# The first cross-attention in another order, and one addition in five pairs of rounded weights made by GpSimd

**Profile.** How to read it: one execution, slowest core, us unless ns; L and a number is a source line. 1 busy time by engine, 2 the same in 40 slices (tenths; PEclk the granted TensorE clock), 3 DMA queues, 4 the chain that set the end, 5 groups by cost and what they waited for, 6 DMA issues and landing times.

```text
span 234.4 us, 3956 instructions; the slowest of 8 cores (229.7 to 234.4 us)
## 1 busy us (share of the span) xinstructions
PE 211.0 (90%) x1603; PEld 150.7 (64%) x1603; DVE 143.3 (61%) x324; ACT 95.2 (41%) x206; POOL 6.6 (3%) x13
## 2 busy tenths in 40 slices
PE   8667699797889799999999988999899999999994
PEld 8324686566888789988885565486653343877462
DVE  1315955656269999999998896776551135227400
ACT  3011153155683797697953353224312113012320
POOL 1000000131000000000000000000000010000000
PEclk9999999999799999999999999999999999999999
DMA  6999999999999999417053999999999999993000
GB/s 155 305 325 321 319 351 318 355 302 288 245 322 351 340 323 347 159 48 313 0 182 92 304 272 201 324 365 347 333 324 327 302 348 361 324 321 166 0 3 22
DMA packets 8462, 60.96 MB, mean 260 GB/s; under 512 B 1764, under 2 KB 2532, under 8 KB 5500
## 3 DMA queue, kind: packets, MB, share of 16 engines
q1 hardware_dynamic: 8364, 60.64, 79.8%
q10 hardware_dynamic: 80, 0.07, 0.1%
HBM read 60.57 MB, written 0.13 MB: 259 GB/s over the span
## 4 chain that ended last, share of the span: by engine, by line
PE 48%; DMA 34%; DVE 9%; SPq 4%; ACT 2%; issue 2%; DVEq 0%
PE ps L250 41%; DMA hBg<-in_hBg 13%; DMA wkr<-in_wkr 9%; DMA fw<-in_fgate 7%; DMA fsc<-in_fsc 5%; PE ps L373 4%; SPq L644 1%; DVE fw L485 1%; DVE fw_q L486 1%; DVE s_st L1340 1%; PE ps L790 1%; ACT Ex L1163 1%; PE ps L926 1%; SPq L595 1%; PE ps L302 0%
## 5 line engine op out<-in xcount | busy, mean ns | idle before, releaser
L250 PE MATMUL ps<-kv,ET 128*128 128x128 f32 x182 | 24.3, 282 | 0.0
L441 ACT COPY ET<-ps 128x512 f32<-128x512 f32 (+2 forms) x32 | 16.9, 537 | 15.9 <-PE ps L373 13.9
L250 PEld LDWEIGHTS ps<-kv,ET 128*128 128x128 f32 x182 | 23.2, 199 | 0.0
L485 DVE TENSOR_TENSOR fw<-fw,fr_m 128x1024 f32<-128x1024 f32 x17 | 20.8, 1225 | 0.6
L486 DVE TENSOR_TENSOR fw_q<-fw,fr_m 128x1024 bf16<-128x1024 f32 x17 | 20.8, 1225 | 0.6
L475 ACT ACTIVATE fr_m<-fw 128x1024 bf16<-128x1024 f32 x18 | 19.1, 1062 | 1.8 <-DMA fw<-in_fgate 1.8
L1163 ACT ACTIVATE Ex<-ps,s_st 128x804 f32<-128x804 f32 (+2 forms) x24 | 16.7, 707 | 6.7 <-DVE s_st L1343 6.6
L373 PE MATMUL ps<-head,Ex 128*128 128x128 f32 x104 | 16.9, 282 | 2.2 <-ACT ET L441 1.6
L1340 DVE TENSOR_REDUCE s_st<-ps 128x1 f32<-128x804 f32 (+2 forms) x24 | 15.7, 702 | 3.0 <-PE ps L250 2.9
L373 PEld LDWEIGHTS ps<-head,Ex 128*128 128x128 f32 x104 | 12.6, 144 | 5.2 <-issue 3.2
L250 PE MATMUL ps<-kvT_hi,qabs_hi 128*128 128x402 f32 (+1 forms) x32 | 12.4, 387 | 0.0
(11 more groups left out here) (249 smaller groups left out, 401.7 us busy)
## 6 DMA issues: line engine op xcount, KB each, us to landing
wq<-in_wq SPq DMA_DIRECT2D x4, 1024.0 KB, 16.5
wo<-in_wo SPq DMA_DIRECT2D x2, 2048.0 KB, 25.2
gwv<-in_gwv SPq DMA_DIRECT2D x2, 2048.0 KB, 20.2
gwk<-in_gwk SPq DMA_DIRECT2D x2, 2048.0 KB, 16.9
gwo<-in_gwo SPq DMA_DIRECT2D x2, 2048.0 KB, 26.9
kcq<-in_kcq SPq DMA_DIRECT2D x2, 1536.0 KB, 19.5
fw<-in_fgate SPq DMA_DIRECT2D x1, 3072.0 KB, 15.8
fw<-in_fup SPq DMA_DIRECT2D x1, 3072.0 KB, 22.6
```

The source lines that it names most:

```text
L250: return pe.matmul(o, lhsT, rhs, start=first, stop=last, skip_group_check=True)
L441: act.copy(ET[:, 4 * k:4 * k + w, :].rearrange("p j r -> p (j r)"), ps[:, 4 + n % 2, 0:w * P]).then_inc(S["et_ready"], 1)
L485: link(dve.tensor_tensor(pair_of(fw, d), pair_of(fw, d), mark, ALU.add))
```

**Starting point.**

- time, median of 3 runs (lowest to highest): 235.97 us (235.13 to 236.22)
- the profiled execution's own time: 236.22 us
- its span on the slowest core: 234.4 us (cores: 229.7 to 234.4)
- PE busy: 211.0 us, 90%
- VectorE (DVE) busy: 143.3 us, 61%
- ScalarE (ACT) busy: 95.2 us, 41%
- GpSimd (POOL) busy: 6.6 us, 3%
- DMA read: 60.57 MB, mean 260 GB/s

**Computes.**

```python
q_hk = (hidden_q @ Wq.T).reshape(Bv, Sv, H, K)
q_big = jnp.einsum('bshk,hkq->bshq', q_hk, w_kc_q)
q_big = _apply_rope(q_big, sin_q[None, :, None, :], cos_q[None, :, None, :])
kv_r = _apply_rope(kv_c, sin_k[None], cos_k[None])
q_r = jnp.einsum('bshq,hqr->bhsr', q_big, W_qr)
k_r = jnp.einsum('bld,hdr->bhlr', kv_r, W_kr)
attn = jax.nn.softmax(jnp.einsum('bhsr,bhlr->bhsl', q_r, k_r), axis=-1)
ctx_c = jnp.einsum('bhsl,bld->bhsd', attn, kv_r)
ctx_lat = jnp.einsum('bhsd,hkd->bhsk', ctx_c, w_kc_kv)
return ctx_lat.transpose(0, 2, 1, 3).reshape(Bv, Sv, H * K) @ Wo.T
```

**Modification.** It has these parts.

- Queries of pairs 0 to 3 get four PSUM banks in place of two, and pairs 2 and 3 buffers of their own (`qa_odd`, `qb_odd`), so that all four `q_big` come before the first `q_turn`.
- PE's list from `half_scores(1, 1)` to `half_scores(3, 1)` is in another order, with `mix(0, ...)` and `turn_probs(1, ...)` ahead of `q_abs(1)`; ScalarE's and VectorE's lists follow it, and some products use other banks.
- Loads are cut finer (`wq`, `kcq`, `fgate`, `fup`), and the first part of `fgate` is issued after the first queries rather than after the second; `fdown` comes before `aw`.
- Of the 18 pairs of blocks, 3 are rounded ahead of the maxima of pair 3 (before: 3, in steps of 1 and 2), then 2, 2, 2, 2 and 1 follow the maxima of pairs 3 to 7 (before: 2 each), and 5 are in the tail (before: 4).
- In five places two pairs of blocks are rounded by `round_pair`: GpSimd makes the addition of the second, VectorE the rest.

```diff
     qb = at("qb", [P, 2, DCQ], 150)
+    qa_odd, qb_odd = at("qa_odd", [P, 2, DCQ], 183.5), at("qb_odd", [P, 2, DCQ], 186.5)
+    rotated = lambda n: (qa_odd[:, n % 2], qb_odd[:, n % 2]) if n in (2, 3) else (qa[:, n % 2], qb[:, n % 2])
...
     S = {k: sem(k) for k in names}
-    wq_loaded = [sem(f"wq_loaded{i}") for i in range(4)]
-    kcq_loaded = [sem(f"kcq_loaded{i}") for i in range(2)]
+    wq_loaded = [sem(f"wq_loaded{i}") for i in range(NC + 2)]
+    kcq_loaded = [sem(f"kcq_loaded{i}") for i in range(3)]
...
     wo_loaded = [sem(f"wo_loaded{i}") for i in range(2)]
-    fw_loaded = [sem(f"fw_loaded{i}") for i in range(3)]
+    fw_loaded = [sem(f"fw_loaded{i}") for i in range(5)]
+    fw_part = {0: 0, 4: 1, NFD: 2, NFD + 3: 3, 2 * NFD: 4}
...
-    qb_bank = lambda n: (2 if n < 4 else 4) + n % 2
-    qrT_bank = lambda n: 4 + n % 2 if n < 4 else 7
+    qb_bank = lambda n: n if n < 4 else 4 + n % 2
+    qrT_bank = lambda n: 4 + n % 2 if n < 4 else 6
+    rank_bank = lambda hf: 6 + hf
+    et_bank = lambda n: 6 if n < 2 else 4 + n % 2
...
-        if n < 4:
+        if n == 1:
+            pe.wait_ge(S["et_ready"], 1)
+        elif n in (2, 3):
             pe.wait_ge(S["qb_used"], n + 5)
-        else:
+        elif n >= 4:
...
         for i, j in enumerate(et_blocks(k)):
-            ins = pe.transpose(ps[:, 4 + n % 2, i * P:(i + 1) * P], Ex[:, g % 2, j * P:(j + 1) * P], ident)
+            ins = pe.transpose(ps[:, et_bank(n), i * P:(i + 1) * P], Ex[:, g % 2, j * P:(j + 1) * P], ident)
...
         n = 4 * g + k
+        if n == 0:
+            pe.wait_ge(S["qrT_ready"], NP0)
...
         act.wait_ge(S["et_full"], n + 1)
-        act.copy(ET[:, 4 * k:4 * k + w, :].rearrange("p j r -> p (j r)"), ps[:, 4 + n % 2, 0:w * P]).then_inc(S["et_ready"], 1)
+        act.copy(ET[:, 4 * k:4 * k + w, :].rearrange("p j r -> p (j r)"), ps[:, et_bank(n), 0:w * P]).then_inc(S["et_ready"], 1)
...
+    R_LEAD, R_PAIR, R_TAIL, R_NET = 3, (0, 0, 2, 2, 2, 2, 1), 5, 1
+    assert R_LEAD + sum(R_PAIR) + R_TAIL + R_NET == 3 * NFD
...
             sized[0] += 1
-            if d % NFD == 0:
-                act.wait_ge(fw_loaded[d // NFD], 16)
+            if d in fw_part:
+                act.wait_ge(fw_loaded[fw_part[d]], 16)
...
+    shared = [R_LEAD + 2 * i + 1 for i in range(4)] + [3 * NFD - R_NET - R_TAIL + 1]
+
+    def round_pair(dve):
+
+        d = whole[0]
+        whole[0] += 2
+        mark, other = fr_m[d % NFS], fr_m[(d + 1) % NFS]
+        dve.wait_ge(S["fr_sized"], d + 2)
+        dve.tensor_scalar(other, other, RLEAST, RV, ALU.max, ALU.mult).then_inc(S["fr_marked"], 1)
+        link(dve.tensor_scalar(mark, mark, RLEAST, RV, ALU.max, ALU.mult))
+        link(dve.tensor_tensor(pair_of(fw, d), pair_of(fw, d), mark, ALU.add))
+        dve.tensor_tensor(fw_q[:, d // NFD, d % NFD, :], pair_of(fw, d), mark, ALU.subtract).then_inc(S["fr_whole"], 1)
+        d += 1
+        dve.wait_ge(S["fr_added"], shared.index(d) + 1)
+        dve.tensor_tensor(fw_q[:, d // NFD, d % NFD, :], pair_of(fw, d), other, ALU.subtract).then_inc(S["fr_whole"], 1)
...
-    R_LEAD, R_PAIR, R_TAIL, R_NET = 1, (0, 2, 2, 2, 2, 2, 2), 4, 1
-    assert R_LEAD + sum(R_PAIR) + R_TAIL + R_NET == 3 * NFD
...
         for hf in range(2):
-            for i in range(2):
-                sp.dma_start(wq[:, 2 * hf:2 * hf + 2, 2 * i:2 * i + 2], a["wq"][hf, i]).then_inc(wq_loaded[2 * hf + i], 16)
-            sp.dma_start(kcq[:, hf], a["kcq"][hf]).then_inc(kcq_loaded[hf], 16)
             if hf == 0:
+                for c in range(NC):
+                    sp.dma_start(wq[:, 0:2, c], a["wq"][0, c // 2][:, :, c % 2]).then_inc(wq_loaded[c], 16)
+                sp.dma_start(kcq[:, 0, 0:2], a["kcq"][0][:, 0:2]).then_inc(kcq_loaded[0], 16)
...
                 sp.dma_start(sinq, a["sinq"]).then_inc(S["tabq_loaded"], 16)
+                sp.dma_start(kcq[:, 0, 2:4], a["kcq"][0][:, 2:4]).then_inc(kcq_loaded[1], 16)
...
                 sp.dma_start(cosk, a["cosk"]).then_inc(S["tabk_loaded"], 16)
+            else:
+                for i in range(2):
+                    sp.dma_start(wq[:, 2:4, 2 * i:2 * i + 2], a["wq"][1, i]).then_inc(wq_loaded[NC + i], 16)
+                sp.dma_start(kcq[:, 1], a["kcq"][1]).then_inc(kcq_loaded[2], 16)
...
+        sp.wait_ge(S["q_full"], 1)
+        sp.dma_start(fw[:, 0, 0:8], a["fgate"][:, 0:8]).then_inc(fw_loaded[0], 16)
+        sp.wait_ge(S["q_full"], 2)
+        sp.dma_start(fw[:, 0, 8:NFQ], a["fgate"][:, 8:NFQ]).then_inc(fw_loaded[1], 16)
         sp.dma_start(kckv, a["kckv"]).then_inc(S["kckv_loaded"], 16)
-        sp.wait_ge(S["q_full"], 2)
-        sp.dma_start(fw[:, 0], a["fgate"]).then_inc(fw_loaded[0], 16)
+        sp.wait_ge(S["qb_full"], 4)
+        sp.dma_start(fw[:, 1, 0:6], a["fup"][:, 0:6]).then_inc(fw_loaded[2], 16)
...
         sp.wait_ge(S["qb_full"], NP0)
-        sp.dma_start(fw[:, 1], a["fup"]).then_inc(fw_loaded[1], 16)
+        sp.dma_start(fw[:, 1, 6:NFQ], a["fup"][:, 6:NFQ]).then_inc(fw_loaded[3], 16)
         sp.dma_start(wo[:, 4:8], a["wo"][:, 4:8]).then_inc(wo_loaded[1], 16)
-        sp.wait_ge(S["qabs_ready"], 2)
+        sp.wait_ge(S["qabs_full"], 2)
+        sp.dma_start(fw[:, 2], a["fdown"]).then_inc(fw_loaded[4], 16)
         sp.dma_start(aw, a["aw"]).then_inc(S["aw_loaded"], 16)
-        sp.dma_start(fw[:, 2], a["fdown"]).then_inc(fw_loaded[2], 16)
...
+        for n, d in enumerate(shared):
+            pool.wait_ge(S["fr_marked"], n + 1)
+            pool.tensor_tensor(pair_of(fw, d), pair_of(fw, d), fr_m[d % NFS], ALU.add).then_inc(S["fr_added"], 1)
...
             for c in chunks:
-                if c % 2 == 0:
-                    pe.wait_ge(wq_loaded[2 * hf + c // 2], 16)
                 if hf == 0:
+                    pe.wait_ge(wq_loaded[c], 16)
                     tokens(pe, 0, c)
+                elif c % 2 == 0:
+                    pe.wait_ge(wq_loaded[NC + c // 2], 16)
...
             hf, j = divmod(n, 4)
+            if n in (0, 2, 4):
+                pe.wait_ge(kcq_loaded[n // 2], 16)
             if j == 0:
-                pe.wait_ge(kcq_loaded[hf], 16)
                 pe.wait_ge(S["qT_ready"], hf + 1)
-            if j >= 2:
-                if hf:
-
-                    pe.wait_ge(S["et_ready"], j - 1)
-                else:
-                    pe.wait_ge(S["qb_used"], n - 1)
+            if n >= 6:
+                pe.wait_ge(S["qb_used"], n - 1)
...
                 if n == 4:
-                    pe.wait_ge(S["qabs_ready"], 1)
+                    pe.wait_ge(S["et_ready"], 2)
...
                 cols = slice(c * P, (c + 1) * P)
-                ins = pe.transpose(ps[:, qrT_bank(n), cols], qa[:, n % 2, cols], ident)
+                ins = pe.transpose(ps[:, qrT_bank(n), cols], rotated(n)[0][:, cols], ident)
                 if n < 4:
-                    ins = mm(pe, ps[:, qrT_bank(n), cols], qb[:, n % 2, cols], ident, False, True)
+                    ins = mm(pe, ps[:, qrT_bank(n), cols], rotated(n)[1][:, cols], ident, False, True)
...
                 if hf:
-                    pe.wait_ge(S["qrd_ready"], 1)
+                    pe.wait_ge(S["qabs_ready"], 1)
             for c in range(NQ):
-                ins = mm(pe, ps[:, 6, j * P:(j + 1) * P], wqr[:, hf, j, c].rearrange("p g r -> p (g r)"), qrT[:, j, c, :], c == 0, c == NQ - 1)
+                ins = mm(pe, ps[:, rank_bank(hf), j * P:(j + 1) * P], wqr[:, hf, j, c].rearrange("p g r -> p (g r)"), qrT[:, j, c, :], c == 0, c == NQ - 1)
...
         queries_turn(0)
-        q_big(0)
         for n in range(4):
-            if n + 1 < 4:
-                q_big(n + 1)
+            q_big(n)
+        for n in range(4):
...
         half_scores(pe, 1, 1)
+        turn_probs(pe, 0, 0)
...
         q_big(5)
-        turn_probs(pe, 0, 0)
+        turn_probs(pe, 0, 1)
+        half_scores(pe, 2, 0)
...
         q_turn(4)
+        q_big(7)
+        q_turn(5)
+        half_scores(pe, 2, 1)
         q_rank(4)
-        turn_probs(pe, 0, 1)
-        q_turn(5)
-        half_scores(pe, 2, 0)
-        q_big(7)
-        q_rank(5)
...
         turn_probs(pe, 0, 2)
+        q_rank(5)
+        q_turn(7)
...
         q_rank(6)
-        q_turn(7)
-        half_scores(pe, 2, 1)
         q_rank(7)
+        mix(pe, 0, 0)
+        turn_probs(pe, 1, 0)
+        mix(pe, 0, 1)
+        turn_probs(pe, 1, 1)
+        half_scores(pe, 3, 0)
+        mix(pe, 0, 2)
+        mix(pe, 0, 3)
         q_abs(1)
-        for g in range(1, NP0 - 1):
-            if g >= 2:
+        turn_probs(pe, 1, 2)
+        turn_probs(pe, 1, 3)
+        half_scores(pe, 3, 1)
+        for g in range(2, NP0 - 1):
+            if g >= 3:
                 half_scores(pe, g + 1, 0)
-                project(pe, g - 2)
+            project(pe, g - 2)
+            if g >= 3:
...
                 turn_probs(pe, g, k)
-            if g >= 2:
-                project_out(pe, g - 2)
+            project_out(pe, g - 2)
...
                 act.wait_ge(S["cleared"], 1)
```

(64 more changed lines are left out.)

**Effect.** The edit cost 0.85% of the run time.

The changed kernel is slower. Its median is 237.78 us over 14 runs, against 235.68 us for the kernel before, run as often on the same chip; the ratio is 1.0085, with a 95% interval of 1.0054 to 1.0115, so about 2 us. What the changed stretch gained was lost right behind it: PE ended the cross-attention earlier than before, then stood still, and worked on at a lower clock.

A forecast was written before the change was run, and what follows sets the result against it. VectorE's rounding, locked out during GpSimd's additions, was taken to become the limit: of PE's 8 us head start, 7 us over five pairs left about 4, near 232 us. It predicted 231.8 us, range 227.8 to 235.4.

The forecast's parts named there:

- PE gets ahead in the cross-attention: First cross-attention, 40 to 125 us: steady loop starts about 8 us earlier, 6.5 us of gaps and some 1.5 of slow clock.
- The first 40 us gain almost nothing: Start of the kernel: almost no gain, since the weights' arrival releases the work at 28.8 us.
- VectorE and GpSimd do not add at once: Shared pairs: VectorE's additions stand still while GpSimd adds, 232 us, chance 0.7; rival, both add at once, 228 us, 0.3.
- A shared pair costs VectorE 1.5 us more, 7 us over five: Five shared pairs of the rounding: GpSimd's 2.7 us addition replaces VectorE's 1.2, so each pair gets 1.5 us longer.
- VectorE ends near 121 us, 4 us earlier than before: Tail of the rounding: VectorE ends near 121 us, PE having arrived at 117; about 4 of the 8 us are left.
- Without the sharing VectorE is done well ahead of PE: Rounding in the cross-attention: VectorE starts earlier, with two or three pairs rounded where one was, so would finish before PE.
- All later work shifts with the stage: After the cross-attention: all later work is released by the stage's end and shifts with it, about 4 us.
- its only way to a slower kernel: Shared pairs: GpSimd's addition over 4 us with VectorE locked out, five pairs 14 us more, 239 us; slower had chance 0.08.

**Why the prediction was wrong.**

The prediction was 231.8 us, a gain of 4 us; the measured change is a loss of 2 us, 1.0085 (1.0054 to 1.0115). The main cause is the shared pair that stands first in the tail of the rounding: GpSimd makes one of its two additions, and it waits for two sizes from ScalarE where a pair of blocks by itself waits for one. VectorE stood still for 5.0 us before a tail of almost 15 us, 3.0 of them for the second size. PE, which had come 4.7 us earlier, waited 5.4 us for the layer norm, and the projection behind that wait ran in part at the lower clock, 2.0 us longer in the mean of the cores. With this one pair rounded by VectorE alone the kernel went from 1.0085 to 0.9915 of the time before.

- **PE gets ahead in the cross-attention. Right, but too large.** The prediction said 8 us: 6.5 us of gaps and 1.5 us of slow clock. PE lost most of its gaps (on the slowest cores, from 40.4 to 59.5 us, it was busy for 19.10 of 19.10 us where it had been for 14.87), and in the median of the cores the result, x, was ready 4.7 us earlier, or 5.9 us if the start, 1.2 us later, is taken out. The 8 us came from the slowest core's profile. Only that core had a granted clock of 0.91 from 59.5 to 78 us, the other seven had 1.00, so the 1.5 us were no property of the kernel; and its gap up to 59.5 us, 4.2 us, was 2.7 us on four of the others.
- **The first 40 us gain almost nothing. Wrong in sign.** They lost 1.2 us. The same bytes came later in smaller pieces (9438 packets over the kernel, before 8462, and 8750 with the first loads put back). With them put back the median core's span fell from 233.8 to 232.2 us, and the work that waits for the last of these weights began at 28.05 us in place of 30.00.
- **VectorE and GpSimd do not add at once. Right.** VectorE's addition took 3.04 us beside GpSimd's of 2.25 us, where it takes 1.23 us alone. The Trainium skill, page "SBUF — State Buffer", section "SBUF: two separate sides", says that a VectorE instruction with two SBUF inputs and a GpSimd instruction that reads SBUF exclude each other for a whole instruction; the trace agrees, with the 3.04 us.
- **A shared pair costs VectorE 1.5 us more, 7 us over five. Mis-sized.** It costs 0.43 us (6.15 against 5.71 us), 2 us over five. GpSimd's addition was taken as 2.7 us and is 2.25 us, and VectorE spends part of it on the second mark. With the tail's pair and the four in the loop all rounded by VectorE alone, the median core's span was 229.3 us, the same as with only the tail's pair put back.
- **VectorE ends near 121 us, 4 us earlier than before. The failed step.** The layer norm began 0.7 us later than before (122.97 against 122.27 us in the median). The sum counted VectorE's work and no wait. ScalarE makes the first size of the tail only after the last copies of its pair (106.4 us on core 0), and the second one after the scaling of the last exponentials (109.4 us). The wait for them, 4.8 to 5.0 us on all cores, is more than twice what the locking cost in all five pairs.
- **Without the sharing VectorE is done well ahead of PE. Wrong, by the same step.** The sum has it end 7 us before 121, at 114, with PE at 117. With every addition made by VectorE it still waited 2.58 us for the first size, had five pairs to round behind it, and the layer norm began 2.9 us after x, at 119.2 us in the median. So it is partly luck that the prediction had VectorE, and not PE, end the stage: it does so with or without the sharing, and the 7 us set down for the lock stood in for waits that were not counted. Whether four pairs in the tail, or an earlier first size, would let VectorE keep up with PE was not run.
- **All later work shifts with the stage. Wrong.** The next projection took 7.2 us in the median in place of 5.38 us. On core 0 the granted clock fell to 0.50, its level of 1.2 GHz, 0.8 us before the projection began at 125.3 us, and was back at 2.4 GHz from 131.3 us on. With 24 idle products in the wait, and the layer norm as late as in the changed kernel, the projection took 5.38 us again on every core, and the ratio fell to 0.9962 (0.9916 to 1.0009). The Trainium skill, page "TensorE: Matmul & The Clock Gate", section "HAM oscillation — how this bites in real kernels", tells of a PE that waits and resumes at half clock; the trace agrees, with a granted clock of 0.64 in the mean of the projection, between its levels of 0.5 (1.2 GHz) and 1.0 (2.4 GHz), after the wait of 5.4 us.
- **The range.** It went from 227.8 to 235.4 us; its only way to a slower kernel was a GpSimd addition of over 4 us. The one that happened, a head start turned into a standing PE and a slow clock, was not among the ways considered.

With three things put right together (the tail's pair rounded by VectorE alone, the first loads as before, 10 idle products in PE's wait) the kernel took 0.9788 of the time before (0.9707 to 0.9869, four runs). What was left of the change, the new order with its banks and buffers, the earlier loads of the feed-forward's weights and the four shared pairs, was worth 5 us then. These were not taken apart. In the kernel with all three, too, the layer norm began 2.9 us after x, so some of PE's head start was still not used.

**What to carry to other kernels.**

When an engine that was last no longer is, follow the next one through its whole list, with its waits and not only its work: a group of instructions that waits for two inputs begins when the later one comes, and it matters most at the head of a long tail that has no pause left in it. A head start for PE is worth something only if PE can go on: here 5.4 us of waiting cost another 1.4 to 3.0 us of slower products behind it, 2.0 in the mean of the cores, and 24 idle products in the wait gave these back. Read the base of such a sum from the median over the cores, not from the slowest core alone.

**What the runs showed of the hardware.**

- GpSimd added 128 x 1024 (f32 and bf16 inputs in SBUF) in 2.25 us, each time with VectorE working beside it, and VectorE alone in 1.23 us. For 128 x 384, with both inputs f32, GpSimd took 1.0 us, so its time grew less than the length did.
- When each had such an addition to make and GpSimd began 0.3 us ahead, VectorE's took 3.04 us and GpSimd's 2.25 us. For VectorE a pair of which GpSimd made one addition took 6.15 us, against 5.71 us alone.
- Behind a wait of PE of 2.4 us the projection was slower (6.7 to 7.1 us in place of 5.38) on six of eight cores, and not on the other two, in each of two kernels; behind 5.4 us it was slower on all eight (6.8 to 8.3 us). With idle products in the wait it took 5.38 us on all eight.
- The same weights in pieces of half the size (4 of 512 KB in place of 2 of 1024 KB, and 2 of 768 KB in place of one of 1536 KB) let the work that waits for the stage's last weights begin 1.2 us later in the median of the cores, 30.00 against 28.76 us.
